# Mamba scans: the products with B as matmuls with diagonals, all products with C on GpSimd, and another order of the items

**Profiler page.** The page is one execution under the profiler, slowest core; times in us unless marked ns, Lnnn a source line. Parts: engine busy times, 40 slices in busy tenths (PEclk is TensorE's granted clock), DMA queues, the critical chain, the costliest instruction groups (busy, mean ns, idle before and its releaser), DMA issues.

```text
span 1664.5 us, 23951 instructions
## 1 busy us (share of the span) xinstructions
PE 1272.1 (76%) x8790; PEld 766.3 (46%) x8790; DVE 986.5 (59%) x1758; ACT 666.0 (40%) x1249; POOL 652.7 (39%) x643
## 2 busy tenths in 40 slices
PE   5457777522686568888779399979988998996996
PEld 2123333311454134444358234445555556685996
DVE  7899899871111788878653454366545554452333
ACT  3744333220354237757832335642323223331332
POOL 1378878367577340000024300035512440044443
PEclk9689898856798669989989779999999999988999
DMA  6247567111232431211001332141000000001113
GB/s 223 104 164 262 208 246 266 41 47 50 79 99 64 170 120 58 59 50 42 10 25 31 113 103 64 38 184 39 1 0 1 0 1 1 1 28 44 48 39 93
DMA packets 75445, 133.80 MB, mean 80 GB/s; under 512 B 12723, under 2 KB 39670, under 8 KB 74688
## 3 DMA queue, kind: packets, MB, share of 16 engines
q1 hardware_dynamic: 66400, 115.97, 21.1%
q0 software_dynamic: 8064, 13.87, 2.5%
q10 hardware_dynamic: 864, 2.43, 0.4%
HBM read 96.22 MB, written 38.38 MB: 81 GB/s over the span
## 4 chain that ended last, share of the span: by engine, by line
PE 48%; DVE 13%; POOL 12%; issue 11%; DMA 7%; ACT 5%; SPq 3%; POOLq 0%; DVEq 0%; ACTq 0%
PE ps L1752 5%; PE ps L3704 5%; POOL sb_arena L1018 4%; POOL xe L1116 4%; PE ps L3716 2%; PE ps L2119 2%; DVE sb_arena L1818 2%; ACT sb_arena L2066 2%; PE ps L644 2%; DMA sb_arena<-xe 2%; PE ps L2102 2%; PE ps L3016 2%; PE ps L3013 2%; PE ps L3005 1%; PE ps L3007 1%
## 5 line engine op out<-in xcount | busy, mean ns | idle before, releaser
L1818 DVE TENSOR_REDUCE sb_arena<-ps 128x2 f32<-128x1024 f32 (+2 forms) x192 | 211.5, 1131 | 61.5 <-PE ps L2347 34.7
L2066 ACT ACTIVATE sb_arena<-ps 128x512 f32<-128x512 f32 (+1 forms) x320 | 160.3, 554 | 59.1 <-PE ps L2119 55.5
L644 PE MATMUL ps<-sb_arena,sb_const 128*128 128x512 f32 x256 | 138.3, 686 | 28.6 <-DVE sb_arena L837 28.6
L831 DVE TENSOR_TENSOR_SCAN sb_arena<-ps,sb_arena 128x1024 f32<-128x1024 f32 x64 | 144.8, 2278 | 3.1 <-ACT ps L926 1.6
L1850 POOL CAST sb_arena<-sb_arena 128x8 bf16<-128x8 f32 (+2 forms) x32 | 6.5, 203 | 294.4 <-DVE sb_arena L1818 150.8
L1752 PE MATMUL ps<-sb_arena 128*32 128x256 f32 (+3 forms) x1856 | 117.7, 362 | 0.4 <-ACT sb_arena L2300 0.2
L3861 DVE TENSOR_TENSOR sb_arena<-sb_arena,ps 128x512 f32<-128x512 f32 x60 | 41.2, 687 | 105.1 <-PE ps L3704 105.1
L644 PEld LDWEIGHTS ps<-sb_arena,sb_const 128*128 128x128 f32 x256 | 56.6, 223 | 95.3 <-issue 54.8
L1116 POOL DMA_INDIRECT xe<-sb_arena x80 | 78.8, 985 | 45.8 <-issue 30.5
L3557 POOL TENSOR_TENSOR sb_arena<-sb_arena 128x512 f32<-128x512 f32 x32 | 40.6, 1270 | 136.8 <-DVE sb_arena L3235 136.8
L1478 POOL DMA_INDIRECT y<-sb_arena x80 | 77.7, 972 | 40.1 <-ACT sb_arena L1432 23.4
(11 more groups left out here) (477 smaller groups left out, 2859.5 us busy)
## 6 DMA issues: line engine op xcount, KB each, us to landing
sb_arena<-bcrows SPq DMA_DIRECT2D x80, 512.0 KB, 6.2
xe<-sb_one SPq DMA_DIRECT2D x31, 260.0 KB, 9.1
sb_Wreg<-e0w SPq DMA_DIRECT2D x24, 256.0 KB, 6.8
sb_arena<-xe SPq DMA_DIRECT2D x16, 325.0 KB, 3.2
y<-sb_zero SPq DMA_DIRECT2D x20, 256.0 KB, 6.6
sb_arena<-y SPq DMA_DIRECT2D x4, 1024.0 KB, 9.0
sb_Wreg<-e1w SPq DMA_DIRECT2D x16, 256.0 KB, 2.8
sb_Wreg<-e3gu SPq DMA_DIRECT2D x1, 4096.0 KB, 14.0
```

The source lines that it names most:

```text
L644: t = e.matmul(k.b(self.Y + c), k.c("ident"), self.hc[i % 4][:, c * 512:(c + 1) * 512], start=False, stop=n == 15)
L831: e.tensor_tensor_scan(self.hh[i % 3], k.pair(2 * (i % 2)).rearrange("p c t -> p (c t)"), self.dB[i % 3], 0.0, MUL, ADD).then_inc(S.scan.s ...
L1818: e.tensor_reduce(dst, src, AX.X, MAX).then_inc(S.mxr.sem, 1)
L2066: e.activation(self.PT[s % 4][:, 2 * h:2 * h + 2, 0:n], bank[:, :, 0:n], ACT.Exp, scale=self.scale).then_inc(S.ex.sem, 1)
```

**Old kernel.**

| | before |
|---|---|
| median of 3 runs | 1660.92 us (1656.41 to 1663.85) |
| profiled execution, its own time | 1666.35 us |
| span of its trace | 1664.5 us |
| busy in the span: TensorE (PE), VectorE (DVE) | 1272.1 us, 986.5 us |
| busy in the span: ScalarE (ACT), GpSimd (POOL) | 666.0 us, 652.7 us |
| mean granted TensorE clock | 0.886 of full speed |

**Reference program.**

```python
u2 = jax.nn.silu(conv + conv_b[None, :, None]).transpose(0, 2, 1)
x_dbl = jnp.einsum('ble,er->blr', u2, W_xp)
dt_lo, Bm, Cm = (x_dbl[..., :R], x_dbl[..., R:R + N], x_dbl[..., R + N:])
dt = jax.nn.softplus(jnp.einsum('blr,re->ble', dt_lo, W_dt) + b_dt)
A = -jnp.exp(A_log)
def step(h, inp):
    dt_t, B_t, C_t, u_t = inp
    dA = jnp.exp(dt_t[..., None] * A)
    h = dA * h + (dt_t * u_t)[..., None] * B_t[:, None, :]
    y_t = jnp.einsum('ben,bn->be', h, C_t)
    return (h, y_t)
_, ys = lax.scan(step, h0, xs)
y = ys.transpose(1, 0, 2) + u2 * D_param
y = y * jax.nn.silu(z)
out = jnp.einsum('ble,ed->bld', y, W_out)
return x + res_scale * out
```

**Modification.** The products with B move to TensorE. Each block of dt*u (128 channels x 1024 times) is transposed once in eight pieces of 128 x 128, copied back over itself by ScalarE, and then used as the stationary operand of eight matmuls per item, whose moving operand is a 128 x 128 diagonal matrix with B on the diagonal. ScalarE makes the eight diagonals of a state by scaling the identity with B (transposed beforehand, in the tile BT). The product lands in PSUM, and dA goes to SBUF instead. The 64 products with C are all on GpSimd, with C spread by 32 DMAs; the matmuls that spread C, and the splitting of C into three parts, are gone. The order of the items now has n outside and eb inside, so that a diagonal and a row of C serve two items; two sums y are therefore open at once, in banks 4-5 and 6-7. The residual scaling on ScalarE is moved partly ahead of the loop.

```diff
-        self.Bs, self.Cs, self.dB, self.hh, self.hc = parts(0, 4), parts(4096, 2), parts(6144, 3), parts(9216, 3), parts(12288, 4)
+        self.dA, self.diag, self.hh, self.Cs, self.hc = parts(0, 3), parts(3072, 2), parts(5120, 4), parts(9216, 4), parts(13312, 3)
...
-        return i // 32, i // 16 % 2, i % 16
+        return i // 32, i % 2, i // 2 % 16
...
-    def load_b(self, e, w, i):
...
+    def load_c(self, e, w, m):
+        S = self.S
+        w.wait_ge(S.bw, 16 * (m // 16 + 1))
+        w.wait_ge(S.du, 4 if m >= 3 else 0)
+        w.wait_ge(S.hcp, 2 * m - 6)
+        e.dma_start(self.Cs[m % 4], self.rows[m // 16, 16 + m % 16:17 + m % 16, :].to_broadcast([128, 1024])).then_inc(self.C[m % 4].sem, 16)
...
-    def spread_c(self, e, w, i):
...
+    def turn_du(self, e, w, n):
...
+        for c in range(8):
+            sc = slice(128 * c, 128 * c + 128)
+            t = e.transpose(view[:, sc], self.du[b][:, eb, sc], k.c("ident"))
+        t.then_inc(S.dT.sem, 1)
+
+    def times_b(self, e, w, i):
+        k, S, (b, eb, n) = self.k, self.S, self.item(i)
+        view = k.pair(2 * (i % 2)).rearrange("p c t -> p (c t)")
...
+        w.wait_ge(S.duc, 2 * b + eb + 1)
+        w.wait_ge(S.dg, i // 2 + 1)
+        w.wait_ge(S.scan, i - 1)
+        for c in range(8):
+            sc = slice(128 * c, 128 * c + 128)
+            t = e.matmul(view[:, sc], self.du[b][:, eb, sc], self.diag[i // 2 % 2][:, sc], start=True, stop=True)
+        t.then_inc(S.dB.sem, 1)
...
     def add_y(self, e, w, i):
+        k, S, (b, eb, n) = self.k, self.S, self.item(i)
+        w.wait_ge(S.hcp, i + 1)
         for c in range(2):
-            t = e.matmul(k.b(self.Y + c), k.c("ident"), self.hc[i % 4][:, c * 512:(c + 1) * 512], start=False, stop=n == 15)
+            t = e.matmul(k.b(self.Y[eb] + c), k.c("ident"), self.hc[i % 3][:, c * 512:(c + 1) * 512], start=False, stop=n == 15)
...
     def pe(self, e, w):
...
+        self.turn_b(e, w)
+        self.turn_du(e, w, 0)
+        self.turn_du(e, w, 1)
+        self.times_b(e, w, 0)
+        self.times_b(e, w, 1)
+        self.turn_du(e, w, 2)
+        self.turn_du(e, w, 3)
         self.start_y(e, w, 0)
...
+        self.start_y(e, w, 1)
+        for i in range(2, 67):
+            if i == 36:
+                self.project_out(e, w, 0)
+            if i < 64:
+                self.times_b(e, w, i)
+            if i - 3 in (32, 33):
+                self.start_y(e, w, i - 33)
+            if i >= 3:
+                self.add_y(e, w, i - 3)
...
     def dve(self, e, w):
...
-        self.rest_dve(e, w, 0)
...
-        self.last_dve(e, w, 0)
...
-            e.tensor_tensor_scan(self.hh[i % 3], k.pair(2 * (i % 2)).rearrange("p c t -> p (c t)"), self.dB[i % 3], 0.0, MUL, ADD).then_inc(S.scan.sem, 1)
-            if not self.on_pool(i):
...
-                e.tensor_tensor(self.two(self.hc[i % 4]), self.two(self.hh[i % 3]), k.pair(self.C), MUL).then_inc(S.hcv.sem, 1)
+            w.wait_ge(S.hcp, i - 3)
+            e.tensor_tensor_scan(self.hh[i % 4], self.dA[i % 3], k.pair(2 * (i % 2)).rearrange("p c t -> p (c t)"), 0.0, MUL, ADD).then_inc(S.scan.sem, 1)
...
     def decay(self, e, w, i):
...
-        e.activation(k.pair(2 * (i % 2)), self.two(self.dt[b][:, eb, :]), ACT.Exp, scale=self.Am[:, eb, n:n + 1]).then_inc(S.dA.sem, 1)
+        w.wait_ge(S.du, 2)
+        w.wait_ge(S.scan, i - 2)
+        e.activation(self.two(self.dA[i % 3]), self.two(self.dt[b][:, eb, :]), ACT.Exp, scale=self.Am[:, eb, n:n + 1]).then_inc(S.dA.sem, 1)
+
+    def diagonal(self, e, w, m):
+        k, S, b, n = self.k, self.S, m // 16, m % 16
+        w.wait_ge(S.btc, 1)
+        w.wait_ge(S.du, 2)
+        w.wait_ge(S.dB, 2 * m - 2)
+        for c in range(8):
+            t = e.activation(self.diag[m % 2][:, 128 * c:128 * c + 128], k.c("ident"), ACT.Identity, scale=self.BT[:, b, c, n:n + 1])
+        t.then_inc(S.dg.sem, 1)
+
+    def turned_act(self, e, w, n):
+        S, b, eb = self.S, n // 2, n % 2
+        w.wait_ge(S.dT, n + 1)
+        e.copy(self.two(self.du[b][:, eb, :]), self.k.pair(self.TURNED[n])).then_inc(S.duc.sem, 1)
...
     def act(self, e, w):
...
+        self.turned_act(e, w, 0)
+        self.turned_act(e, w, 1)
         self.decay(e, w, 0)
+        self.diagonal(e, w, 0)
         self.decay(e, w, 1)
...
+        self.diagonal(e, w, 1)
+        self.decay(e, w, 2)
+        self.turned_act(e, w, 2)
+        self.turned_act(e, w, 3)
+        for m in range(31):
+            self.decay(e, w, 2 * m + 3)
+            if m < 30:
+                self.diagonal(e, w, m + 2)
+                self.decay(e, w, 2 * m + 4)
...
     def pool(self, e, w):
...
-        self.stack_pool(e, w)
...
         for i in range(64):
...
-            e.tensor_tensor(self.dB[i % 3], self.du[b][:, eb, :], self.Bs[i % 4], MUL).then_inc(S.dB.sem, 1)
...
+            m = i // 2
+            w.wait_ge(S.scan, i + 1)
+            w.wait_ge(self.C[m % 4], 16 * (m // 4 + 1))
+            w.wait_ge(S.acc, i - 2)
+            e.tensor_tensor(self.hc[i % 3], self.hh[i % 4], self.Cs[m % 4], MUL).then_inc(S.hcp.sem, 1)
```

More of the change, by code:

```diff
@@ L37 @@
 NCONST = _o
-CONSTB = [("identb", 128), ("ustrict", 128), ("onesb", 128), ("selc", 16 * 128),
-          ("w0T", 128), ("w1T", 128), ("m0", 128), ("m1", 128)]
+CONSTB = [("identb", 128), ("ustrict", 128), ("onesb", 128), ("w0T", 128), ("w1T", 128), ("m0", 128), ("m1", 128)]
 CBOFF = {}
@@ L439 @@
 class Mamba:
-    SLOTS = [(0, 1), (2, 3)]
-    C, Y = 4, 6
+    Y = [4, 6]
     def __init__(self, k):
@@ L461, in __init__ @@
         self.bc = A.take(2048).rearrange("p (b t) -> p b t", b=2)
-        self.low = A.take(1024)
-        self.bcs = A.take(1024).bitcast(BF16).rearrange("p (b t) -> p b t", b=2)
-        self.mid = A.take(512).bitcast(BF16)
+        self.BT = A.take(256).rearrange("p (b c n) -> p b c n", b=2, n=16)
         self.wxp = A.take(2 * 104).rearrange("p (e c) -> p e c", e=2)
@@ L473, in __init__ @@
             g_win=16, g_wxp=16, g_wout=16, stats=4, eps=1, sd=2, rs=2, xnv=12, xnp=4, tp=4, fxv=2, fxa=2, Aexp=1, Aneg=1, Dd=2,
-            ip=4, conv=4, u2=4, zp=4, sz=4, zcp=2, xp=2, bc=2, bw=32, hi=1, sub=2, md=1, stk=1, low=2, lw=1, hi1=1, md1=1, stk1=1, lw1=1,
+            ip=4, conv=4, u2=4, zp=4, sz=4, zcp=2, xp=2, bc=2, bw=32, bt=1, btc=1, dT=4, duc=4, dg=32,
             dtm=4, sabs=4, tm=2, tma=2, ex1=4, up1=4, ln=4, tq=4, tr=4, dt=4, du=4, p1=1, res=16,
-            B0=256, B1=256, B2=256, B3=256, C0=128, C1=128, csp=48, dA=64, dB=64, scan=64, hcv=48, hcp=16, acc=64,
+            C0=128, C1=128, C2=128, C3=128, dA=64, dB=64, scan=64, hcp=64, acc=64,
             yd=4, gate=4, op=2, ox=2)
+        self.C = [S.C0, S.C1, S.C2, S.C3]
         self.ready = (S.stats, 4)
-        self.ends = [(S.op, 2), (S.stats, 4), (S.res, 16), (S.dB, 64), (S.hcp, 16)]
+        self.ends = [(S.op, 2), (S.stats, 4), (S.res, 16), (S.dB, 64), (S.hcp, 64)]
     def two(self, v):
@@ L507, in wait_m @@
             w.wait_ge(self.S.tma, n - 1)
[L509 to L512, removed]
     def rows_out(self, e, w, b):
@@ L539, in sp @@
         self.rows_out(e, w, 0)
[L540 to L543, removed]
+        for m in range(3):
+            self.load_c(e, w, m)
         self.rows_out(e, w, 1)
[L545 to L553, removed]
+        for m in range(3, 32):
+            self.load_c(e, w, m)
+            if m < 19:
+                clear_rows(k, e, w, k.dram("y0", 8192)[512 * (m - 3):512 * (m - 2)], 512, k.zeroed)
+            elif m < 23:
+                clear_rows(k, e, w, k.dram("y1", T)[512 * (m - 19):512 * (m - 18)], 512, k.zeroed)
+            if m >= 20:
                 w.wait_ge(S.gate, 2)
                 w.wait_ge(S.op, 1)
-                load_w_part(k, e, "e0", i - 38)
+                load_w_part(k, e, "e0", 2 * m - 40)
+                load_w_part(k, e, "e0", 2 * m - 39)
     def transposes(self, e, w, c):
@@ L606, in project_dt, with turn_b @@
         t.then_inc(S.dtm.sem, 1)
-    def spread_c(self, e, w, i):
-        k, S, (b, eb, n) = self.k, self.S, self.item(i)
[L610 to L618, removed]
+    def turn_b(self, e, w):
+        k, S = self.k, self.S
+        w.wait_ge(S.bc, 2)
+        w.wait_ge(k.g_const, 16)
+        w.wait_ge(S.zcp, 1)
+        for b in range(2):
+            for c in range(8):
+                at = 128 * b + 16 * c
+                t = e.transpose(k.b(6)[:, at:at + 16], self.bc[0:16, b, 128 * c:128 * c + 128], k.c("ident")[0:16, 0:16])
+        t.then_inc(S.bt.sem, 1)
+    TURNED = [6, 4, 6, 4]
+    def turn_du(self, e, w, n):
+        k, S, b, eb = self.k, self.S, n // 2, n % 2
+        w.wait_ge(S.du, n + 1)
+        if n == 0:
+            w.wait_ge(S.btc, 1)
+        elif n == 1:
+            w.wait_ge(S.sabs, 4)
+            w.wait_ge(S.tma, 2)
+        else:
+            w.wait_ge(S.duc, n - 1)
+        view = k.pair(self.TURNED[n]).rearrange("p c t -> p (c t)")
+        for c in range(8):
[3 more added lines that the diff above has]
```

(154 more changed lines are left out.)

20 lines of the change are left out of this document (removed).

**Predicted.** The prediction took TensorE as the new bound: 237 us of items, about 252 us with its other work, and a start about 3 us earlier, so some 15 us more. It gave 1675 us, 8 in 10 between 1660 and 1694.

**Effect.** The edit cost 0.95% of the run time.

The changed kernel takes 1677.47 us (median of 10 runs, 1671.68 to 1682.65) against 1660.68 us for the kernel before (10 runs, 1655.91 to 1668.32): a ratio of 1.0095, with a 95% interval of 1.0074 to 1.0117. It is slower, by about 17 us. The profiled execution after took 1677.88 us, its span is 1675.8 us, and its mean granted TensorE clock is 0.903. Span against span the difference is 11.3 us; the profiled execution of before was itself 5.7 us above the median of its runs.

A forecast was written before the change was run, and what follows sets the result against it.

The forecast's parts named there:

- would make TensorE the bound: Mamba loop of 64 items: TensorE becomes the new bound, 237 us for the items, about 252 us with its other work.
- 3.71 us: TensorE's work for one loop item, product with B plus addition to y, against 3.55 us in the whole loop before.
- the loop end some 18 us later than before: End of TensorE's work in the loop: near 332 us instead of 314.
- tighter packing: TensorE's loop work: a little off the some 15 us more that the kernel would take.
- an addition at 1.80: TensorE in the loop: adding one item to y costs 3.60 / 2 = 1.80 us when packed.
- a product with B at 1.91: TensorE in the loop: eight full float32 matmuls an item, 1.91 us, from the out-projection's sixteen in 3.82 us.
- the way to a gain: Prologue gains 8 us and TensorE runs 0.2 us an item tighter: about 1656 us; faster by over 0.5% given 0.13.
- a prologue 8 us shorter: Before the loop: the prologue gains 8 us, one half of the strongest way to the other side.
- the 3.8 that was estimated: TensorE in the loop: transposes of the last two blocks of dt*u, estimated like the same matmuls, 3.8 us.
- 3 us earlier: Start of the loop: about 3 us earlier, since GpSimd's early products no longer slow VectorE's prologue.
- ScalarE's copies and diagonals ahead of the first item: Start of the loop: ScalarE work that now stands before the first item, given no size.
- VectorE sets the pace of the loop before: Mamba loop before: VectorE's scans and products with C, 145 and 59 us, set the pace of the 227.5 us loop.

**Why the prediction was right in its direction and size, and where its terms were off.**

**Main cause: TensorE became the bound, and its other work now lengthens the loop.** The prediction said that the eight float32 matmuls of 128x128 for each item, with the additions to y, would make TensorE the bound. That is what happened: in the loop of the changed kernel TensorE is busy 100.00 of 100 us at full granted clock, and an item takes 3.50 us, 1.78 for the products with B and 1.72 for the addition. With half of the matmuls with B left out the kernel took 1619.0 us instead of 1677.5: 58.5 us less, where 64 x 0.89 = 57 had been worked out, and an item took 2.61 us. The rival, that ScalarE's exp holds the scans, as the profile's row of the scan has it for 59.6 of their 77.9 us of idle time, fell: with half of each exp left out the loop took 240.5 us, against 240.6.

The prediction also said that an item would need more of TensorE (3.71 us) than the whole loop took for one before (3.55). That did not happen. An item takes 3.50 us, and the first 31 steps from scan to scan take 110.1 us, against 110.5 before, so the change put one pace in the place of an equal one. The loss lies in what TensorE does besides the items: since it has next to no slack left, that work now comes on top. It shows where the sequence changes, with 10.50 us between two scans, and the last 32 steps take 120.8 us, against 113.5.

**The sum.** From its first product with B to the next block's transposes TensorE needs 241.0 us (83.39 to 324.38): 64 x 3.50 = 224 us, and about 17 us around them, which are the four starts of y (7.4 us), the out-projection of the first sequence (3.7), the transposes of the second (1.9), the first products at a granted clock of 0.70 (5.2 us for two items, 1.5 more than the next two) and short waits (1.2 for ScalarE's copies, 1.4 for the residual). The kernel before comes to the same transposes 231.4 us after its first scan (83.27 to 314.64). So the end of the loop came 9.7 us later: the first scan 3.65 us, the 63 steps to the last scan 6.9 us more, and 0.8 us less behind it.

The runs lost 16.8 us by their medians, the two traces 11.3, and the loop explains 9.7 of either. What follows the loop is the same work in all of these kernels, and it took 1349.9 us in the trace before, 1351.4 in the trace after and 1345.6 in that of the kernel with one copy moved in the prologue; so it differs by some us from one execution to the next, and where the rest of the 16.8 us lies no trace here shows. That 1675 us came within 2.5 us of the measured 1677.5 is therefore partly luck: the prediction had the loop end some 18 us later than before, with a little taken off for tighter packing, and it ended 9.7 later.

**Too much for an item.** The prediction took 3.71 us for an item, from an addition at 1.80 and a product with B at 1.91, both read from short bursts, whose duration includes the run-out of the last matmul. In the unbroken stream, where the next one starts meanwhile, they cost 1.72 and 1.78: 0.21 us less an item, 13 us in all. This is the 0.2 us that the prediction had named as the way to a gain; the other half of that way, a prologue 8 us shorter, did not come. The transposes cost 1.9 us and not the 3.8 that was estimated from matmuls of the same shape: the 16 transposes show as 16 records, one each, where a matmul shows as two (it is not so that both show as two, as was said of them ahead of the prediction).

**Too little for the start.** The prediction let the loop begin 3 us earlier, at about 80 us, since GpSimd would no longer slow VectorE's prologue; it named ScalarE's copies and diagonals ahead of the first item, but no number for them. The mechanism is there: the product that took 3.25 us takes 1.22 now that GpSimd stands idle. But the change also put a copy into ScalarE's program ahead of the softplus of the first sequence, and that copy waits for transposes that TensorE makes late: 4.99 us of standstill. TensorE's products began at 83.39 us, and the first scan came 3.65 us later than before. With the copy moved behind the work of the second sequence and nothing else changed, the products began at 78.24 us and the kernel took 1672.5 us. So the two errors, 13 us too much for the items and 3 too little at the start, with smaller ones, partly cancelled: the end of the loop was forecast near 332 us and came at 324.

**The bound before was misread.** The prediction said that VectorE sets the pace of the loop before, by its 204 us of work. A copy of that kernel with half of the columns of VectorE's products left out (44 of them cut from 1.22 to 0.69 us, 23 us) came only 6 us below the kernel before. So VectorE did not hold that loop alone; that GpSimd held it with VectorE is likely from its 80 products of 2.35 us and from the scans' waits for them, and not shown. This did the sum no harm, since it started from the measured length of the loop and not from the relief of VectorE. The change relieved both engines, and the changed kernel with half of its matmuls with B, 44.5 us under the kernel before, shows that the room was there. TensorE's full set of matmuls took all of it and more.

**What to carry to other kernels.**

Before work is moved to an engine that looks half idle, add up everything that it will then do, at its packed pace, and set that against the present length of the loop: here 64 x (1.78 + 1.72) us of items look equal to what the loop took before, and only with the 17 us around them does the sum of 241 against 231 us show the loss. A float32 matmul with a diagonal is no cheap way to scale columns: it computes 128 products for each one that is wanted, and the eight of an item took 1.78 us of TensorE, where GpSimd's whole product takes 2.36. And an engine that is busy 92% of the time need not be worth relieving alone: 23 us less work for VectorE brought 6 us. A copy of the kernel with half of one engine's work left out tells that in one run.

**What the runs showed of the hardware that was not expected.**

The releaser that a row names can be the one of two that came last by 0.06 us: 59.6 us of idle time named for ScalarE's exp became 73.9 us named for TensorE when the exp was cut in half, with no change of the loop's length.

TensorE's granted clock was 0.87 to 0.89 in the loop before, where it was busy 71 to 76% of the time, and 1.00 in the loop after, where it was busy 98.5 to 100%. The first four records of additions before, after 25.76 us of idle time and at a granted clock of 0.60 between 86 and 91 us, took 3.52 us (at 86.86 us); four in the stream after take 1.88 us (at 243.94 us). The fuller engine was the faster one.

Sixteen float32 transposes of 128x128 took 1.91 us, and eight float32 matmuls of the same shape 1.78 to 1.95 us: half the cost each. The Trainium skill, in "TensorE: Matmul & The Clock Gate" (section "Terms"), says of the transpose mode that it is four times faster for float32. The traces here show a factor of two against the matmuls as they are paced here; that these transposes use that mode no row says.

Beside GpSimd's products VectorE's products of two SBUF operands took 3.25 us, and 1.22 us with GpSimd idle (78.40 us in the trace after); the scan, with one operand in PSUM, stayed at 2.28 us throughout. The Trainium skill, in "SBUF — State Buffer" (section "Who interferes with whom"), says that a VectorE instruction contends with a GpSimd instruction that reads SBUF when it has two SBUF inputs, and does not with at most one outside certain fast modes; the traces agree. The cost turns up in another place, too: the eight normalisations of 128x128 after the loop, with one SBUF tensor each, took 4.17 us (from 320.18 us) where they took 2.19 before. The first of them alone took 2.38 us, about as long as GpSimd's last product beside it (320.13 to 322.48 us); the other seven were not slowed, at 0.34 us each.
